# An audio tower with wkv attention and routed experts: the next pair's running maximum and lead stand ahead of this pair's Newton steps

**Trace summary.** One profiled execution on the slowest core, in us unless ns is written; L12 is line 12 of the kernel. 1 busy time (PEld: TensorE's weight loads), 2 busy tenths in 40 slices (PEclk: granted clock), 3 DMA queues, 4 the chain that ended last, 5 costly groups with the idle time before them and its releaser, 6 DMA issues.

```text
span 1216.4 us, 23239 instructions
## 1 busy us (share of the span) xinstructions
PE 993.0 (82%) x5564; PEld 815.2 (67%) x5565; DVE 712.1 (59%) x1748; ACT 641.0 (53%) x1301; POOL 491.3 (40%) x412
## 2 busy tenths in 40 slices
PE   3875888788878864640499999999999999999996
PEld 1433463535353533430499999999999999999995
DVE  2367978797878779668144445454444444444443
ACT  3486958585868584534144444444444444444442
POOL 0001018182728284587234343343434333333333
PEclk8986868787878786765699999999999999999999
DMA  3000103030303026432132232323223232332322
GB/s 102 14 13 1 39 0 88 4 88 4 91 1 91 10 68 253 139 123 68 36 45 44 42 44 41 46 43 43 43 42 46 41 43 43 42 46 40 45 43 30
DMA packets 73122, 63.47 MB, mean 52 GB/s; under 512 B 24747, under 2 KB 68727, under 8 KB 72439
## 3 DMA queue, kind: packets, MB, share of 16 engines
q0 software_dynamic: 31296, 25.68, 14.6%
q1 hardware_dynamic: 41783, 37.27, 10.4%
HBM read 30.15 MB, written 32.57 MB: 52 GB/s over the span
## 4 chain that ended last, share of the span: by engine, by line
PE 57%; DVE 14%; issue 11%; ACT 9%; POOL 6%; DMA 2%; SPq 1%; POOLq 0%; DVEq 0%; ACTq 0%
PE ps L592 19%; PE ps L616 12%; PE ps L602 7%; PE ps L619 7%; POOL slots L856 5%; ACT mixed_cols L673 2%; DVE st L913 2%; DVE wkv_cols L946 2%; ACT rows_s L673 2%; PE ps L576 2%; DMA slots<-rows_s,posu 1%; PE ps L620 1%; PE ps L578 1%; DVE wkv_cols L953 1%; DVE late_cols L998 1%
## 5 line engine op out<-in xcount | busy, mean ns | idle before, releaser
L893 POOL DMA_INDIRECT out_rows<-yb,ids x132 | 206.0, 1560 | 387.7 <-DMA out_rows<-yb,ids 258.2
L856 POOL DMA_INDIRECT slots<-rows_s,posu x128 | 208.9, 1632 | 132.2 <-issue 131.9
L833 ACT ACTIVATE midt_hi<-ps 128x384 fp32r<-128x384 f32 x264 | 115.3, 489 | 233.2 <-PE ps L602 233.1
L1240 DVE SCALAR_TENSOR_TENSOR yb<-ps,xb,y_lo 128x192 f32<-128x192 f32 x132 | 55.2, 418 | 308.3 <-ACT y_lo L821 281.2
L616 PE MATMUL ps<-w_s,midt_hi 128*128 x792 | 196.0, 356 | 1.5 <-DVE yb L1240 1.5
L1255 DVE TENSOR_TENSOR midt_lo<-ps,midt_hi 128x384 fp32r<-128x384 f32 x264 | 133.7, 548 | 0.4 <-ACT midt_hi L833 0.3
L616 PEld LDWEIGHTS ps<-w_s,midt_hi 128*128 128x128 f32 x792 | 125.4, 189 | 4.8 <-issue 2.6
L619 PEld LDWEIGHTS ps<-w_s,midt_lo 128*128 128x128 f32 x792 | 125.6, 189 | 0.0
L619 PE MATMUL ps<-w_s,midt_lo 128*128 x792 | 125.4, 267 | 0.0
L602 PE MATMUL ps<-ident,mid 128*128 128x128 f32 x792 | 109.1, 274 | 0.0
L886 POOL CAST ids<-xb 128x1 uint32<-128x1 f32 x132 | 100.5, 762 | 5.5 <-DMA xb<-slots 5.5
(11 more groups left out here) (201 smaller groups left out, 2163.7 us busy)
## 6 DMA issues: line engine op xcount, KB each, us to landing
xb<-slots SPq DMA_DIRECT2D x132, 98.0 KB, 1.9
out_rows<-late_cols SPq DMA_DIRECT2D x8, 750.0 KB
w_s<-in_w SPq DMA_DIRECT2D x4, 1152.0 KB, 9.5
late_cols<-in_x SPq DMA_DIRECT2D x9, 390.6 KB
w1b_hl<-in_w1b SPq DMA_DIRECT2D x4, 768.0 KB, 7.2
w1a_lo<-in_w1a SPq DMA_DIRECT2D x4, 768.0 KB, 12.5
out_rows<-yb,ids POOLq DMA_INDIRECT x132, 3.5
slots<-rows_s,posu POOLq DMA_INDIRECT x128, 4.5
```

The source lines that it names most:

```text
L833: act.activation(midt_hi[:, half * FC // 2:(half + 1) * FC // 2, :], ps[:, MT[half], 0:F // 2].rearrange("p (c m) -> p c m", m=128), ACT.C ...
L856: pool.indirect_dma_start(out=slots, out_offset=bass.IndirectOffsetOnAxis(posu[:, k, g:g + 1], 0), in_=xrow[:, k, g, :], in_offset=None, b ...
L893: pool.indirect_dma_start(out=out, out_offset=bass.IndirectOffsetOnAxis(ids[j % 2][:, 0:1], 0), in_=yb[j % 2][:, :], in_offset=None, bound ...
```

**Timings so far.**

| | us |
|---|---|
| median of 3 runs (lowest to highest) | 1217.35 (1217.28 to 1226.74) |
| the profiled execution's own time | 1218.25 |
| its span | 1216.4 |
| PE busy | 993.0 (82%) |
| DVE busy | 712.1 (59%) |
| ACT busy | 641.0 (53%) |
| POOL busy | 491.3 (40%) |

**Task.**

```python
def _wkv(w, u, k, v):
    def step(carry, kv):
        p, q, o = carry                      # o: running maximum
        kt, vt = kv
        no = jnp.maximum(o, u + kt)
        A = jnp.exp(o - no);      Bc = jnp.exp(u + kt - no)
        y = (A * p + Bc * vt) / (A * q + Bc)
        no2 = jnp.maximum(w + o, kt)
        A2 = jnp.exp(w + o - no2); B2 = jnp.exp(kt - no2)
        return ((A2 * p + B2 * vt, A2 * q + B2, no2), y)
    ...
# attention: einsum(sigmoid(r) * y, Wo), with k, v, r projected from mixed neighbouring frames
# experts:
score = relu(x @ Wr1.T + br1) @ Wr2.T + br2
_, idx = jax.lax.top_k(score, 2)             # two experts of eight for each token
w = softmax(score of the two)                # the two weights
out = sum over the two of w * (relu(x @ W1.T + b1) @ W2.T + b2)
h = h + attention(layernorm(h));  h = h + experts(layernorm(h))
```

**Patch.** The running maximum and the lead of pair i stand between numerator and newton1 of pair i-1, where they stood behind the routing of pair i-2. They get a semaphore of their own, and ACT waits for it and, ahead of writing a2 and b2_, for POOL's product and for newton2 of the pair before. POOL's gated numerator goes to qq's columns from 1, where b_v's product was, where it went to b1_; gated reads it there. weight_sum and weight_rec stand at the head of label, one turn later, where they stood at the end of the turn.

```diff
--- before.py
+++ after.py
@@ -138,7 +138,8 @@
         mix_vec = Steps(sem("mix_vec"), "v k r")
         mix_pe = Steps(sem("mix_pe"), "v k r")
         mix_act = Steps(sem("mix_act"), "v k r")
-        wkv_vec = Steps(sem("wkv_vec"), "max lead q_scan b2v p_scan aq ap den bv num newton1 newton2 z")
+        lead_vec = Steps(sem("lead_vec"), "max lead")
+        wkv_vec = Steps(sem("wkv_vec"), "q_scan b2v p_scan aq ap den bv num newton1 newton2 z")
         wkv_act = Steps(sem("wkv_act"), "ea2 a2 eb2 b2 ea a eb b lnden rden")
         wkv_pool = Steps(sem("wkv_pool"), "sn")
         ao_pe = Steps(sem("ao_pe"), "o0 o1 o2 o3")
@@ -696,8 +697,10 @@
                         f, t, k, r, o = i + 2, i + 1, i, i - 1, i - 2
                         frames_too, T, K, R, O = (c in stages for c in "FTKRO")
                         if R:
-                            after(act, wkv_vec, "lead", r)
+                            after(act, lead_vec, "lead", r)
+                            after(act, wkv_pool, "sn", r - 1)
                             clamped_exp("a2", r, a2, -1.0, blockcols(neg_s, 0))
+                            after(act, wkv_vec, "newton2", r - 1)
                             clamped_exp("b2", r, b2_, 1.0, blockcols(chan_s, DECAY))
                         if O and not R:
 
@@ -866,7 +869,7 @@
                         if R:
                             after(pool, wkv_vec, "num", r)
                             after(pool, mix_act, "r", r)
-                            pool.tensor_tensor(b1_[:, :, :], a2[:, :, :], gate[:, :, :], ALU.mult).then_inc(wkv_pool.sem, 1)
+                            pool.tensor_tensor(qq[:, :, 1:], a2[:, :, :], gate[:, :, :], ALU.mult).then_inc(wkv_pool.sem, 1)
                         if T:
                             after(pool, tok_act, "xt2", t)
                             after(pool, att_pe, "score", t - 3)
@@ -945,13 +948,12 @@
                         for n in range(3):
                             mm = dve.tensor_tensor_scan(om[:, n, 1:], w[n // 2].to_broadcast([128, FRAMES]), k[:, n, :],
                                                         NEG, ALU.add, ALU.max)
-                        mm.then_inc(wkv_vec.sem, 1)
+                        mm.then_inc(lead_vec.sem, 1)
 
                     def lead(p, k):
-                        after(dve, wkv_vec, "max", p)
-
-                        dve.tensor_tensor(b1_[:, :, :], om[:, :, 0:FRAMES], k[:, :, :], ALU.subtract).then_inc(wkv_vec.sem, 1)
-                        after(dve, wkv_vec, "lead", p)
+                        after(dve, lead_vec, "max", p)
+
+                        dve.tensor_tensor(b1_[:, :, :], om[:, :, 0:FRAMES], k[:, :, :], ALU.subtract).then_inc(lead_vec.sem, 1)
 
                     def scan(p, dst, ready):
 
@@ -995,7 +997,7 @@
                     def gated(p):
                         after(dve, wkv_vec, "newton2", p)
                         after(dve, wkv_pool, "sn", p)
-                        dve.scalar_tensor_tensor(z[:, :, :], z[:, :, :], -1.0, b1_[:, :, :], ALU.mult, ALU.mult).then_inc(wkv_vec.sem, 1)
+                        dve.scalar_tensor_tensor(z[:, :, :], z[:, :, :], -1.0, qq[:, :, 1:], ALU.mult, ALU.mult).then_inc(wkv_vec.sem, 1)
 
                     def add_attention(p):
                         for n, b in enumerate(O_BANKS):
@@ -1063,6 +1065,8 @@
 
                     def label(p, xrow):
 
+                        weight_sum(p)
+                        weight_rec(p)
                         done("rec", p)
                         after(dve, att_act, "copy", p)
                         dve.tensor_copy(xrow[:, 0, :, WEIGHT], tmp[:, 3, :]).then_inc(rt_vec.sem, 1)
@@ -1137,6 +1141,10 @@
                             denominator(r)
                             b_v(r, vs[1 - par])
                             numerator(r)
+                        if K:
+                            running_max(k, ks[par])
+                            lead(k, ks[par])
+                        if R:
                             newton1(r)
                             newton2(r)
                             gated(r)
@@ -1146,12 +1154,6 @@
                             as_numbers(o)
                             one_hot(o)
                             count(o)
-                        if K:
-                            running_max(k, ks[par])
-                            lead(k, ks[par])
-                        if O:
-                            weight_sum(o)
-                            weight_rec(o)
 
                     dve.memset(le[32:64, :, :], 1.0).then_inc(consts_set, 1)
                     dve.memset(xt[:, :, 0:1], 0.0).then_inc(consts_set, 1)
```

**Estimate beforehand.** The bound was a ring in the pair loop ending on DVE: Newton steps, gating, routing, running_max, lead, mix v, then PE's projection. Seven turns of 3.57 us gave 25 us off about 1217, forecasting 1193 us, range 1184 to 1207.

**After the run.** The edit saved 0.72% of the run time.

The changed kernel takes 1214.77 us (median of 12 runs, 1208.28 to 1219.33) beside 1221.49 us for the kernel before (12 runs timed beside it, 1217.28 to 1227.53): a ratio of 0.9928, 95% interval 0.9900 to 0.9956. By the ratio that is about 8.8 us, by the two medians 6.7 us, where about 25 us were forecast.

The account below looks back on a forecast made before the run.

Parts of the forecast that it names:

- The scans and lead fit into DVE's wait for the reciprocal: Between numerator and newton1: scans and lead, 5.07 us, fit into DVE's wait for ACT's reciprocal, 7.95 us in that turn.
- DVE's mix v comes some 5.4 us earlier: At the turn's end: with scans and lead moved away, DVE's mix v was to come some 5.4 us sooner.
- PE can gain 3.57 us, its idle time before project v, in each of seven turns, 25 us in all: Before PE's projection of v: 3.57 us of idle time saved in each of seven turns, 25 us in all.
- DVE, too, gains 3.5 to 4 at mix k, since label waits for the rank: At mix k, which releases project k: DVE gains 3.5 to 4 us, as label's carry waits for the rank.
- The first two turns may give 5 us: In the pair loop's first two turns, without a full routing: a possible gain of 5 us.
- POOL's product may stretch the scans by 2.46 us: Beside the scans, POOL's 2.84 us product may add 2.46, making the moved work 7.5 us, still under 7.95.
- The way to no gain: Pair loop: scans and lead doubled, newton1 2 us late, ACT and POOL's scatters hold the turn; about 1217 us; within 1%: 0.13.
- The expert blocks inherit the shift: After the pair loop: the expert blocks follow unchanged, 25 us earlier.

**Why the prediction was wrong.**

The direction was right: faster. The size was not: about 25 us were forecast, 1193 us with a range of 1184 to 1207, and the time is 1214.77 us, 0.72% under the kernel before by the ratio of the runs.

The main cause of the small gain is that PE had little slack in most turns, that is, little idle time before its projection of v, which waits for DVE's mix v (the blend of neighbouring frames that PE projects to v; mix k is the one for k). Moving the scans and the lead took 5 us out of DVE's way at the end of a turn, but PE's chain (the score, the next frames' DFT, the attention output and the rank, the matmuls that count tokens by expert) ends only 0 to 4.0 us ahead of where DVE used to end, and now sets the turn: in the changed kernel DVE's label, the step that writes each token's weight and slot, waits 20.0 us in all for the rank.

- **The scans and lead fit into DVE's wait for the reciprocal.** Right: newton1's idle time in eight pairs fell from 51.5 to 2.1 us.
- **DVE's mix v comes some 5.4 us earlier.** Right about the place: mix v is now ready before PE is, by 4.6 us in the turn at 291 us (291.44 to project v at 296.06), where PE had waited 1.08 us for it.
- **PE can gain 3.57 us, its idle time before project v, in each of seven turns, 25 us in all.** This is the step that failed. The bound was the right one, but it was read from one turn and multiplied by seven. The trace before has 0, 0.89, 3.57, 1.08, 2.68 and 3.98 us in the six turns that have such a project v, 12.2 us in all, and 2.7 us of slack behind the rank in the one after. The turn read was the second largest, and for a reason seen nowhere near the wait: in it z (the gated output) ended at 230.67, after the last Square of the next frames' spectrum (230.38), because a POOL subtraction beside it had stretched the gating to 4.18 us. In the next turn z was ready at 287.53, and the attention output waited for that Square until 291.98. A late z moves DVE's tail and PE's start together; an early z moves DVE alone, and PE's slack shrinks. The largest slack, 3.98 us, came with a faster clock of PE: there the attention output and the rank took 5.6 us (409.15 to 414.70), against 7.4 in the turn of 1.08 (292.03 to 299.39), with a granted clock of 1.00 and 0.74.
- **DVE, too, gains 3.5 to 4 at mix k, since label waits for the rank.** The wait was named, and it is there, but the gain was sized by the same mistake. In the turn of 3.57 us, mix k came 15.9 us behind z where it had come 19.3 (230.61 to 246.51, 230.67 to 249.94), 3.4 us better as forecast; in the next one 20.2 where it had come 21.3 (284.23 to 304.46, 287.53 to 308.81), 1.1 us better, which is that turn's idle time of PE. Over the six turns it is 12.0 us better (117.2 to 105.2).
- **The first two turns may give 5 us.** They gave nothing: the first pair's z ends 3.0 us later (116.06 to 119.02), 1.8 us of it lost by the numerator before it (102.07 to 103.87) and 1.2 by a late newton1.
- **POOL's product may stretch the scans by 2.46 us.** It stretched them by 2.6 to 3.1 in a turn (5.97 to 6.50 against 3.37), and newton1 was late by 1.18 and 3.24 us in two pairs, the first and the seventh, where the reciprocal came only 6.4 and 3.7 us behind the numerator in the trace before (7.9 in the others between); in those it was late by 0.17 at most. With the product cut to 8 columns the kernel took 1208.13 us, 4 to 7 us less, with an interval that overlaps the changed kernel's.
- **The way to no gain: scans of twice their length, and the turn held at its old length by ACT's work and POOL's 16 scatters.** The scans came near that (6.50 against 3.35), but the turn was not held by the scatters: ahead of the normalisation that waits for them ACT was idle for 1.3 us in all.
- **The expert blocks inherit the shift.** As far as can be seen: the last pair's z ends 6.2 us earlier (507.67 to 501.51), the first block's first step on DVE starts 6.4 us earlier (593.55 to 587.19), and the span is 7.5 us shorter.

The balance of the two traces, from one end on DVE to the next: 3.0 us lost up to the first pair's z, 12.0 gained from z to mix k over six turns, 5.2 lost from mix k to the next z over the same turns, 2.4 gained from the seventh z to the last. That is 6.2 us at the last z, beside 7.5 in the spans and 8.8 by the ratio of the runs. The idle times of 12.2 us match the 12.0 in all, but not turn by turn (2.68 us of slack gave 0.29, and 0.89 gave 1.62), so part of that match is luck. Of the 5.2 lost, the seventh pair alone has 6.6: newton1 is 3.2 late, and from mix k to ACT's copy of k it is 7.8 us (416.63 to 424.47) where it was 5.0 (427.00 to 431.98), with PE's granted clock at 0.62 there and at 1.00 before. In the fifth pair the same stretch had a granted clock of 0.74 before and 1.00 after, and 1.7 us came back.

That PE is the bound was shown by leaving out one piece of its work in both kernels, the part of the output projection that runs over 64 rows. Without it the kernel before took 1217.36 us, 4.1 us less by the medians but with an interval of the ratio that includes 1, and PE merely waited longer for mix v: from z to mix k the six turns took 118.6 us, where they had taken 117.2. The changed kernel took 1201.35 us, 13.4 us less, with an interval of the ratio (0.9796 to 0.9873) wholly below that of the changed kernel (0.9900 to 0.9956); from z to mix k the six turns took 92.4 us, where they had taken 105.2, and DVE's wait for the rank fell from 20.0 to 7.8 us. The same work of PE cost nothing at that place before and 12.8 us after. With label moved behind mix k and nothing left out the time was 1210.09 us, not apart from the changed kernel's by the intervals: mix k came 2.8 us sooner behind the rank, but PE's projection of k then waited 1.1 us more, for label to read the rank, and the later scatters pushed POOL's product beside newton1, which took 4.75 us where it had taken 1.71.

What stays open: the 1.8 us at the first pair. From 40 to 50 us, ahead of everything that was moved, the granted clock is 1.00 in both traces with the old order and 0.83 in all four with the new one; no run tells why. And what label's move would give if POOL's product came ahead of the scatters was not tried.

**What to carry to other kernels.**

When a piece is moved off the engine that ends a turn, the gain is at most the smallest slack of the other engines at that point, in each turn: add up the idle time before the released instruction over all turns, and do not multiply the one that you looked at. Ask of that slack what starts the other engine's chain; where two waits end close together, one turn can show the one and the next turn the other. To tell a new bound from a new cost, cut the same piece of the suspected engine's work in both kernels: a bound shows as a cut that is worth much more in the one than in the other.

**What the runs showed of the hardware.**

In these traces DVE and POOL block one another for whole instructions. In the changed kernel at 271 us POOL's product (128x1500) was released 0.17 us into the first of the three scans (128x500) and took 4.19 us, where in the kernel before, with DVE idle, the same pair's product took 3.35; one of the three scans then took 4.30 us, against 1.17 alone, while the other two kept 1.17 and 1.20. The excess of that one scan (3.1 us) is near the product's own length, and the product's excess (0.84 us) near what was left of the first scan (1.0). The Trainium skill, SBUF — State Buffer, section "Who interferes with whom", says that a VectorE instruction with two SBUF inputs contends with a GpSimd one that reads SBUF, since its second input comes through an interface that the two share, and calls the shared ports an exclusive lock; this trace agrees. So the product does not stretch the chain by its length alone, but falls on whichever DVE instruction stands beside it: 3.1 us on a scan in a wait that absorbs it, and, in the kernel whose label stands behind mix k, 3.0 us on newton1 (4.75 against 1.71), where less absorbs it. An operation as small as 125x8 suffers too: the subtraction at line 1028 took 0.17 us at its shortest and 1.76 beside POOL's difference.

TensorE's clock is at its lower level in much of the stretch that is now on the critical path: 1.2 GHz (granted clock 0.50) from 225 to 231 us and from 284 to 292 us before, and from 281 to 289 us and 339 to 347 us after, with 0.61 over the whole stretch from 281 us to the rank's end at 296.23. Ahead of it, in the trace before, PE waited 2.91 us for ACT, ran transposes, waited 1.15 us for ACT again and ran more of them (276 to 281 us, granted clock 0.78); the score's matmuls, 128x8 each, then ran at the lower level, with PE busy throughout (3.00 of 3.00 us from 281 to 284). So the work of PE that sets this turn is for the most part done at half speed; in the turn at 403 us the attention output and the rank ran at a granted clock of 1.00 and took 5.6 us (402.84 to 408.40), where here they took 7.6 (288.60 to 296.23).
